# Residual sums through an identity product, the router's normalising on GpSimd, cosines from absolute angles, and a new order of pieces in the first phase of a decoder kernel

**Profile.** One profiled execution on the slowest core, in us unless ns is written; L12 is line 12 of the kernel. 1 busy time (PEld: TensorE's weight loads), 2 busy tenths in 40 slices (PEclk: granted clock), 3 DMA queues, 4 the chain that ended last, 5 costly groups with the idle time before them and its releaser, 6 DMA issues. The chain is left out here.

```text
span 3673.0 us, 57604 instructions
## 1 busy us (share of the span) xinstructions
PE 3190.3 (87%) x21302; PEld 2143.6 (58%) x21302; DVE 2443.8 (67%) x4877; ACT 1771.3 (48%) x3179; POOL 1193.8 (33%) x1868
## 2 busy tenths in 40 slices
PE   4788888888888888869999787789999999999996
PEld 2455555555555555446666555466666666666664
DVE  4588888887788887624211176577777777777774
ACT  3666666666666666311111032344554454545442
POOL 3344444444444444210000153123333332333222
PEclk8899999999999999879999999799999999999998
DMA  4866666666666666333333243434433433443330
GB/s 91 144 96 92 92 92 92 92 92 92 92 91 91 91 90 85 43 109 114 120 122 110 87 146 113 56 48 66 60 52 57 66 57 52 59 69 52 51 45 12
DMA packets 291101, 301.17 MB, mean 82 GB/s; under 512 B 35242, under 2 KB 278426, under 8 KB 290820
## 3 DMA queue, kind: packets, MB, share of 16 engines
q1 hardware_dynamic: 276420, 273.41, 44.9%
q0 software_dynamic: 6144, 15.68, 1.4%
q10 hardware_dynamic: 8256, 8.39, 0.7%
HBM read 95.51 MB, written 50.40 MB: 40 GB/s over the span
## 5 line engine op out<-in xcount | busy, mean ns | idle before, releaser
L492 DVE TENSOR_REDUCE xa_mx<-bank 128x2 f32<-128x512 f32 x1024 | 659.5, 686 | 234.7 <-PE bank L482 233.2
L596 ACT ACTIVATE xa_p<-bank 128x512 f32<-128x512 f32 x1024 | 577.6, 596 | 443.7 <-PE bank L586 440.9
L607 DVE SCALAR_TENSOR_TENSOR xa_p<-xa_p,bank 128x1024 f32<-128x1024 f32 x256 | 311.4, 1217 | 71.3 <-PE bank L575 49.6
L619 PE MATMUL bank<-xa_p,xa_v 128*32 128x256 f32 x4096 | 279.2, 391 | 18.6 <-DVE xa_p L607 18.6
L920 ACT ACTIVATE xa_p<-bank 128x384 f32<-128x384 f32 x512 | 231.7, 493 | 120.8 <-PE bank L908 72.2
L586 PE MATMUL bank<-xa_qs,xa_ks 99*128 99x256 bf16 x1024 | 196.0, 285 | 96.3 <-DMA xa_qs<-xa_row 38.3
L586 PE MATMUL bank<-ex_w,xa_ks 99*128 99x256 bf16 x1024 | 191.9, 280 | 72.3 <-ACT xa_p L596 37.9
L1935 POOL DMA_INDIRECT sa_y<-expert_out,sa_s x64 | 70.7, 1105 | 509.7 <-POOLq L1836 483.6
L1749 PE MATMUL bank<-ex_w,ex_h 128*128 128x256 f32 x1024 | 223.9, 379 | 1.0 <-issue 0.9
L1719 PE MATMUL bank<-ex_xt,ex_w 128*128 128x512 f32 x512 | 224.2, 596 | 0.7 <-ACT ex_xt L1710 0.7
L1730 ACT ACTIVATE ex_h<-bank,ex_b 128x512 f32<-128x512 f32 x64 | 44.0, 687 | 361.3 <-PE bank L1719 361.3
(11 more groups left out here) (282 smaller groups left out, 6806.3 us busy)
## 6 DMA issues: line engine op xcount, KB each, us to landing
ex_w<-ra_parts SPq DMA_DIRECT2D x384, 128.0 KB, 5.3
xa_ks<-xa_pk SPq DMA_DIRECT2D x384, 128.0 KB, 4.6
ex_w<-in_L_ffn_W SPq DMA_DIRECT2D x32, 1024.0 KB, 7.1
xa_qs<-xa_pq SPq DMA_DIRECT2D x192, 128.0 KB, 5.7
ex_w<-xa_pq SPq DMA_DIRECT2D x192, 128.0 KB, 6.7
ra_x<-in_x SPq DMA_DIRECT2D x32, 256.0 KB
xa_ctx<-in_ctx_t SPq DMA_DIRECT2D x64, 128.0 KB, 4.3
queue<-zeros ACTq DMA_DIRECT2D x4, 2048.0 KB, 8.1
```

What stands on the lines that cost most here:

```text
L492: c.nc.vector.tensor_reduce(c.xa.row_max[:, :, n], halves(c.banks[2 + n % 2]), AX.X, ALU.max).then_inc(s.max_taken, 1)
L596: c.nc.scalar.activation(c.xa.p_beside[:, n // 2 % 4, :, n % 2, :], halves(c.banks[n % 2]), ACT.Exp, scale=SCALE).then_inc(s.exp, 1)
L607: c.nc.vector.scalar_tensor_tensor(out=p, in0=p, scalar=1.0, in1=c.banks[bank][:, :].unsqueeze(1).broadcast_to([P, TC, 2 * S]), op0=ALU.mi ...
L619: m = c.nc.tensor.matmul(bank[WIDE * quad:WIDE * quad + WIDE, at + q0:at + S], v[:, kc, 4 * g + quad, :], p(4 * g + quad, kc), start=(kc = ...
```

**Old kernel.**

| what | value |
|---|---|
| median of three runs | 3676.26 us (3671.95 to 3680.55) |
| profiled execution | 3674.73 us |
| its span in the trace | 3673.0 us |
| TensorE, matmuls | 3190.3 us busy, 87% |
| VectorE | 2443.8 us busy, 67% |
| ScalarE | 1771.3 us busy, 48% |
| GpSimd | 1193.8 us busy, 33% |
| mean granted TensorE clock | 0.961 |

**Task.**

```python
# x: (32, 256, 256) float32, ctx_768: (32, 256, 192); 16 heads of 16
x = x + attention0(layernorm(x))
    # theta_q = xn / (1 + |w_q|) + b_q, theta_k likewise
    # index = round(theta * 1024 / 2pi) mod 1024; sin and cos of the grid angle
    # Q = [cos_q, sin_q], K = [cos_k, sin_k]; causal softmax(Q K^T / sqrt(32)) V, then out_w
x = x + cross_attention0(layernorm(x), ctx_768)
    # q, k, v with biases; clip(q k^T / 4, +-10000); softmax; @ Wo + bo
x = x + experts(layernorm(x))
    # 16 experts, the largest logit chooses, 512 slots for each expert
x = x + attention1(...); x = x + cross_attention1(...); x = x + fp4_feed_forward(...)
```

**Change tried.**

- Both residual sums of phase A leave VectorE. TensorE adds the residual into the projection's PSUM bank by a product with the identity (two more matmuls of 256 columns for each projection), and ScalarE copies the bank to SBUF.
- The router's normalising moves from VectorE to GpSimd.
- VectorE computes and wraps only one set of indices. ScalarE makes the cosine as sin(pi/2 - |angle|), where one sine over both halves stood before.
- Every piece of phase A has a new place in its engine's order; the last slot goes from 573 to 894 past the last sequence's start.
- The semaphore for the cross attention's sum is now raised in the last phase alone, so its counts lose B.

```diff
+def token_residual(c, bank, left, right, residual):
+
+    ps = c.banks[bank]
+    for tc in range(TC):
+        out = ps[:, tc * D:(tc + 1) * D]
+        c.nc.tensor.matmul(out, c.consts.ident[:, :], residual[:, tc, :], start=True, stop=False)
+        for k in range(KC):
+            m = c.nc.tensor.matmul(out, left[:, k, tc * P:(tc + 1) * P], right[:, k, :], start=False, stop=(k == KC - 1))
+    return m
+
...
-    token_matmuls(c, bank, c.ra.o_t, c.wa.Wo).then_inc(s.projected, 1)
+    token_residual(c, bank, c.ra.o_t, c.wa.Wo, c.ra.x[b % 4]).then_inc(s.projected, 1)
     c.bank_out[bank] = (s.added, b + 1)
 
 
-def dve_ra_add(c, bank, b):
-    s, r = c.ra.s, c.ra
-    c.dve.wait_ge(s.projected, b + 1)
-    c.dve.wait_ge(c.xa.s.added, b - 3)
-    c.nc.vector.tensor_tensor(r.x1[b % 4][:, :, :], halves(c.banks[bank]), r.x[b % 4][:, :, :], ALU.add).then_inc(s.added, 1)
+def act_ra_add(c, bank, b):
+
+    s = c.ra.s
+    c.act.wait_ge(s.projected, b + 1)
+    c.act.wait_ge(s.ended, b - 3)
+    c.nc.scalar.activation(c.ra.x1[b % 4][:, :, :], halves(c.banks[bank]), ACT.Copy).then_inc(s.added, 1)
...
-def dve_a_end(c, b):
+def pe_a_project(c, bank, b):
+    s = c.xa.s
+    c.pe.wait_ge(s.o_t, b + 1)
+    c.pe.wait_ge(c.ra.s.x1, b + 1)
+    c.pe.wait_ge(*c.bank_out[bank])
+    token_residual(c, bank, c.xa.o_t, c.wx.Wo, c.ra.x1[b % 4]).then_inc(s.projected, 1)
+    c.bank_out[bank] = (c.ra.s.ended, b + 1)
+
+
+def act_a_end(c, bank, b):
 
     s, r, par = c.ra.s, c.ra, b % 2
-    c.dve.wait_ge(s.x2_out[par], 16 * (b // 2))
-    c.dve.wait_ge(s.x1, b + 1)
-    c.dve.wait_ge(c.rt.s.ln, 4 * (b - 1))
-    dve_xa_add(c, 6, r.x1[b % 4], r.x2[par], b)
+    c.act.wait_ge(c.xa.s.projected, b + 1)
+    c.act.wait_ge(s.x2_out[par], 16 * (b // 2))
+    c.act.wait_ge(c.rt.s.xn, b - 1)
+    c.nc.scalar.activation(r.x2[par][:, :, :], halves(c.banks[bank]), ACT.Copy).then_inc(s.ended, 1)
 
 
 def sp_a_end(c, rows, b):
     s, par = c.ra.s, b % 2
-    c.sp.wait_ge(c.xa.s.added, b + 1)
+    c.sp.wait_ge(s.ended, b + 1)
...
-            m = dve.tensor_scalar(r.index[:, 1, n, k, :], ps[:, k, :], scale[:, k:k + 1], shift[:, k:k + 1], ALU.mult, ALU.add)
+            m = dve.tensor_scalar(r.index[:, n, k, :], ps[:, k, :], scale[:, k:k + 1], shift[:, k:k + 1], ALU.mult, ALU.add)
     m.then_inc(s.index, 1)
     c.dve.wait_ge(s.index, b + 1)
-    dve.tensor_scalar(r.index[:, 0], r.index[:, 1], LUT // 4, None, ALU.add).then_inc(s.wrapped, 1)
-    c.dve.wait_ge(s.wrapped, 2 * b + 1)
-    whole = r.index[:, :, :, :, :].rearrange("p a n c s -> p (a n c s)")
+    whole = r.index.rearrange("p n c s -> p (n c s)")
     dve.tensor_scalar(whole, whole, LUT - 1, None, ALU.bitwise_and).then_inc(s.wrapped, 1)
 
 
 def act_ra_sines(c, b):
-    s, r = c.ra.s, c.ra
-    c.act.wait_ge(s.wrapped, 2 * b + 2)
-    c.nc.scalar.activation(r.sine[:, :, :, :, :].rearrange("p a n c s -> p (a n c s)"),
-                           r.index[:, :, :, :, :].rearrange("p a n c s -> p (a n c s)"), ACT.Sin,
-                           bias=c.consts.minus_pi[:, 0:1], scale=2.0 * math.pi / LUT).then_inc(s.sine, 1)
+
+    s, r, act = c.ra.s, c.ra, c.nc.scalar
+    cosine, sine = (r.sine[:, a].rearrange("p n c s -> p (n c s)") for a in range(2))
+    index = r.index.rearrange("p n c s -> p (n c s)")
+    c.act.wait_ge(s.wrapped, b + 1)
+    act.activation(cosine, index, ACT.Abs, bias=c.consts.minus_pi[:, 0:1], scale=2.0 * math.pi / LUT).then_inc(s.sine, 1)
+    c.act.wait_ge(s.sine, 3 * b + 1)
+    act.activation(cosine, cosine, ACT.Sin, bias=c.consts.quarter[:, 0:1], scale=-1.0).then_inc(s.sine, 1)
+    act.activation(sine, index, ACT.Sin, bias=c.consts.minus_pi[:, 0:1], scale=2.0 * math.pi / LUT).then_inc(s.sine, 1)
...
-def dve_rt_normed(c, b):
-    s, r = c.rt.s, c.rt
-    c.dve.wait_ge(s.pow, b + 1)
-    c.dve.wait_ge(s.turned, b - 2)
-    c.dve.wait_ge(s.rows_out[b % 3], 32 * (b // 3))
+def pool_rt_normed(c, b):
+    s, r, x, pool = c.rt.s, c.rt, c.ra.x2[b % 2], c.nc.gpsimd
+    c.pool.wait_ge(s.pow, b + 1)
+    c.pool.wait_ge(s.turned, b - 2)
+    c.pool.wait_ge(s.rows_out[b % 3], 32 * (b // 3))
     for k in range(TC):
-        m = c.nc.vector.tensor_scalar(r.xn[b % 3][:, k, :], c.ra.x2[b % 2][:, k, :], r.mv[:, k, 0:1], r.rstd[:, k:k + 1],
-                                      ALU.subtract, ALU.mult)
-    m.then_inc(s.ln, 1)
+        m = pool.tensor_scalar(r.xn[b % 3][:, k, :], x[:, k, :], r.mv[:, k, 0:1], r.rstd[:, k:k + 1], ALU.subtract, ALU.mult)
+    m.then_inc(s.xn, 1)
...
-LAST_A = (B - 1) * SLOTS_A + 573
+LAST_A = (B - 1) * SLOTS_A + 894
...
 def pe_phase_a(c):
-        for b, k in due(n, SLOTS_A, 449, 2, H):
+        for b, k in due(n, SLOTS_A, 782, 2, H):
             pe_xa_score(c, b, k)
-        for b, _ in due(n, SLOTS_A, 491):
+        for b, _ in due(n, SLOTS_A, 826):
             pe_xa_turn_sums(c, b, 1)
-        for b, _ in due(n, SLOTS_A, 493):
+        for b, _ in due(n, SLOTS_A, 830):
             pe_xa_turn_out(c, b)
-        for b, k in due(n, SLOTS_A, 235, 2, H):
+        for b, k in due(n, SLOTS_A, 570, 2, H):
             pe_ra_score(c, b, k)
-        for b, k in due(n, SLOTS_A, 402, 2, H):
+        for b, k in due(n, SLOTS_A, 735, 2, H):
             pe_xa_max(c, b, k)
-        for b, _ in due(n, SLOTS_A, 441):
+        for b, _ in due(n, SLOTS_A, 769):
             pe_xa_turn_rows(c, 2, 2, b)
-        for b, _ in due(n, SLOTS_A, 306):
+        for b, _ in due(n, SLOTS_A, 641):
             pe_xa_turn(c, 6, b)
-        for b, _ in due(n, SLOTS_A, 310):
+        for b, _ in due(n, SLOTS_A, 649):
             pe_xa_queries(c, 6, c.wx, b)
-        for b, _ in due(n, SLOTS_A, 543):
+        for b, _ in due(n, SLOTS_A, 876):
             pe_rt_turn(c, 0, b)
...
 def act_phase_a(c):
-        for b, _ in due(n, SLOTS_A, 307):
+        for b, _ in due(n, SLOTS_A, 641):
             act_xa_xn_t(c, 6, b)
-        for b, k in due(n, SLOTS_A, 448, 2, H):
+        for b, k in due(n, SLOTS_A, 782, 2, H):
             act_xa_exp(c, b, k)
-        for b, k in due(n, SLOTS_A, 241, 2, H):
+        for b, k in due(n, SLOTS_A, 579, 1, H):
             act_ra_exp(c, b, k)
-        for b, _ in due(n, SLOTS_A, 444):
+        for b, _ in due(n, SLOTS_A, 771):
             act_xa_rows(c, 2, 2, b)
```

More of the change, by code:

```diff
@@ L171, in setup_constants @@
     k.zeros = c.sb("zeros", [P, D])
-    k.minus_pi, k.minus_clamp = c.sb("minus_pi", [P, 1]), c.sb("minus_clamp", [P, 1])
+    k.minus_pi, k.quarter, k.minus_clamp = (c.sb(n, [P, 1]) for n in ("minus_pi", "quarter", "minus_clamp"))
     k.pick = c.sb("pick", [6 * H, H, P], BF16)
@@ L693, in pe_xa_project @@
     token_matmuls(c, bank, c.xa.o_t, w.Wo).then_inc(s.projected, 1)
-    c.bank_out[bank] = (s.added, b + 1)
+    c.bank_out[bank] = (s.added, b - B + 1)
 def dve_xa_add(c, bank, residual, out, b):
@@ L714, in setup_rotary @@
     r.sine = c.sb("ra_sine", [P, 2, 2, KC, S])
-    r.index = r.sine[:, :, :, :, :].bitcast(I32)
+    r.index = r.sine[:, 1].bitcast(I32)
     r.parts = c.sb("ra_parts", [P, 2, 2, 2, KC, S], F16)
@@ L726, in setup_rotary @@
     s.xn_turned, s.xn_t, s.v_made, s.v = (c.sem("ra_" + n, B) for n in ("xnT", "xnt", "vproj", "v"))
-    s.index, s.wrapped, s.sine = c.sem("ra_idx", B), c.sem("ra_mod", 2 * B), c.sem("ra_sin", B)
+    s.index, s.wrapped, s.sine = c.sem("ra_idx", B), c.sem("ra_mod", B), c.sem("ra_sin", 3 * B)
     s.high, s.low = c.sem("ra_high", B), c.sem("ra_low", 4 * B)
@@ L732, in setup_rotary @@
     s.normed, s.o_turned, s.o_t = c.sem("ra_nrm", 4 * B), c.sem("ra_oT", B), c.sem("ra_ot", B)
-    s.projected, s.added = c.sem("ra_oproj", B), c.sem("ra_res", B)
+    s.projected, s.added, s.ended = c.sem("ra_oproj", B), c.sem("ra_res", B), c.sem("a_end", B)
     s.x1, s.x2_out = c.sem("x1_biased", B), c.pair("x2_out", 16 * B // 2)
@@ L1088, in dve_rt_stats @@
     s, r, dve = c.rt.s, c.rt, c.nc.vector
-    c.dve.wait_ge(c.xa.s.added, b + 1)
+    c.dve.wait_ge(c.ra.s.ended, b + 1)
     for k in range(TC):
@@ L1092, in dve_rt_stats @@
     m.then_inc(s.ln, 1)
-    c.dve.wait_ge(s.ln, 4 * b + 1)
+    c.dve.wait_ge(s.ln, 3 * b + 1)
+    c.dve.wait_ge(s.xn, b)
     for k in range(TC):
@@ L1293, in pe_phase_a @@
             pe_ra_turn_sums(c, b, 0)
-        for b, _ in due(n, SLOTS_A, 287):
+        for b, _ in due(n, SLOTS_A, 617):
             pe_ra_turn_sums(c, b, 1)
-        for b, _ in due(n, SLOTS_A, 291):
+        for b, _ in due(n, SLOTS_A, 622):
             pe_ra_turn_out(c, b)
-        for b, _ in due(n, SLOTS_A, 293):
+        for b, _ in due(n, SLOTS_A, 625):
             pe_ra_project(c, 6, b)
-        for b, _ in due(n, SLOTS_A, 280):
+        for b, _ in due(n, SLOTS_A, 613):
             pe_xa_keys(c, 6, c.wx, b)
-        for b, _ in due(n, SLOTS_A, 321):
+        for b, _ in due(n, SLOTS_A, 655):
@@ L1313, in pe_phase_a @@
             pe_rt_turn(c, 0, b)
-        for b, _ in due(n, SLOTS_A, 546):
+        for b, _ in due(n, SLOTS_A, 877):
             pe_rt_logits(c, 3, b)
-        for b, _ in due(n, SLOTS_A, 562):
```

(127 more changed lines are left out.)

36 lines of the change are left out of this document (18 added, 18 removed).

**Forecast.** TensorE's own work and waits were taken as the bound. Per sequence, 2 us of waits gone less 1.0 us of added products gave 1.0 us net, 32 us in all: 3644 us, range 3600 to 3692 us.

**After the run.** The changed kernel took 3544.2 us in the median (3541.41 to 3549.35, four runs) against 3674.11 us for the kernel before.

A forecast was written before the change was run, and what follows sets the result against it.

The forecast's parts named there:

- The bound: Steady part of phase A: TensorE is the closest bound, working about 39 us of a sequence's 45.3 us, idle about 6.
- the size of the waits that go: TensorE in phase A: 2 us of waits per sequence were expected to go, of 2.6 us counted.
- three waits: TensorE's waits in 9 sequences: maxima's rows' transfer 10.9 us, turned activations before queries 7.0 us, VectorE's normalised output 5.2 us.
- The measure: Distances in TensorE's order: turned rows to first score 8 to 13 slots, turn to queries 4 to 8.
- Products on TensorE: Phase A: four added identity matmuls of 128x256 float32 per sequence, 0.24 us each, cost 1.0 us.
- ScalarE and VectorE as expected: Phase A, per sequence: VectorE loses 3.5 of some 36 us, ScalarE gains 2.4 on 31; neither bounds the period.
- The fill: Start of phase A's pipeline: claimed to be hardly longer with the new order.
- The other side: Phase A: waits merely move, ScalarE being in both residual chains, and identity products are paid in full, 3708 us; slower 0.24.

**Why the prediction was wrong.**

**The main cause.** The new order of the pieces puts independent products of TensorE behind steps whose result has to travel through ScalarE or a transfer, so that TensorE works where it waited before. With the order alone, and no work moved, the kernel took 3562.04 us against 3674.5 us, 112 of the 130 us. Moving one projection ahead of one waiting score in the kernel before gave 29 us. Taking such products away at four places of TensorE's order in the changed kernel cost 157 us, of which the refilled waits themselves are some 67 us (2.1 us in each of 32 sequences) and the rest came with them at other places. TensorE's idle time fell from 6.35 to 1.9 us a sequence by the change.

**The bound was read rightly.** The prediction took TensorE's own work and its waits for what counts, and it said that the gain had to come from shorter waits. Both hold.

**The step that failed is the size of the waits that go.** The prediction expected 2 us of waits per sequence to go, and priced that against 1 us of added products. Measured were 4.45 us of idle time gone (6.35 less 1.9). It counted three waits, together 2.6 us, and these went whole: for the transfer of the maxima's rows, for the turned input of the queries and for VectorE's normalised output. It left out the second longest, TensorE's wait for ScalarE's copy of the turned router input, 13.7 us in 13 sequences or 1.05 us each. Filling that wait alone gave the 29 us above. Some 0.8 us remain, from small waits that it left out too, for the exponentials, the clip and the mask. The large wait that it left out, in the kernel before, 500 to 1100 us (total us, times, longest us):

```profile
PE bank L586 <- ACT rt_xnt L1131: 13.7, 13, 1.2
```

**The measure was wrong too.** The prediction compared distances in slots, 8 against 13 and 4 against 8. A slot is a place in the order and may hold nothing, or 2 us of products. For the turned rows the time to the first score stayed at 3.6 to 3.8 us; what changed was how much of it TensorE worked, 2.7 us before and all of it after.

**Products on TensorE: mis-sized.** The prediction took a record of 0.24 us for a product and came to 1.0 us for the four identity products. But a float32 product stands as two records. From its start to the next instruction the projection with its identity products takes 2.63 us in the kernel after (985.56 to 988.19 us), and without them 1.83 us in the kernel before with the projection one slot earlier (1015.18 to 1017.01 us). That makes 0.8 us for two, about 1.6 us for the four. Yet TensorE's busy time rose by 0.15 us a sequence only, from 39.8 to 39.95 us, so its other products took about 1.4 us less. Why was not separated; the granted clock of the stretch rose from 0.99 to 1.00, and TensorE waited some 5 times a sequence instead of 10. The sum then is: 4.45 us of idle time less and 0.15 us of work more are the 4.3 us by which a sequence got shorter. Nor would the kernel be faster without the identity products. With the two sums back on VectorE it took 3555.1 us, 11 us more by the medians: TensorE was busy 1.0 us less a sequence and idle 1.4 us more, most of all for VectorE's clip, 17.1 us in 14 sequences against 6.7 us.

**ScalarE and VectorE as expected, and of little weight.** The absolute pass was priced at half of the 2.0 us sine; the three passes of 1024 elements took 1.16, 1.15 and 1.13 us. VectorE's work fell from 37.0 to 32.1 us a sequence, more than the 3.5 us forecast. Of that 1.66 us come from its normalising of the attention input, which no longer runs beside GpSimd's subtractions and fell from 1337 to 507 ns an instruction. The order did that, and the prediction didn't see it. With this meeting alone taken out of the kernel before, by one place of GpSimd's order, the kernel gained 10 us. The router's normalising back on VectorE left the time at 3542.22 us: on which of the two engines it runs has no effect in the changed kernel.

The Trainium skill's page "Perfetto Trace Analysis", section "Optimizing Scalar/DVE Operations", warns that moving work between VectorE and GpSimd might not help because they share an SBUF read port. The run with the normalising put back, 3542.22 us against 3544.2 us, agrees that it didn't help; that the port is the reason, no run here shows.

**The fill.** The prediction held the pipeline's fill to be hardly longer. It is shorter: the first sequence reaches its router sum at 198.4 us instead of 218.9 us, 20.5 us of the gain. With the order alone it was 195.9 us, so this too is the order's.

**The other side.** The prediction's strongest way to a slower kernel was that the waits only move, since ScalarE now stands in both residual chains, and that the identity products are paid in full: 3708 us. With the new order it didn't come. With the moved work in the old order the kernel took 3813.12 us, 139 us more than before and 105 us above that figure, though VectorE was relieved. TensorE's waits had a smaller part in it than its work: per sequence its idle time rose by 1.2 us and its busy time by 3.0 us, at a granted clock of 0.95 against 0.99.

**What stays open.** The order alone gives 112 us, and the rest of 18 us is the moved work's in the new order. It goes with VectorE: with the order alone TensorE's two longest waits were for VectorE's clip, 26.7 us in 14 sequences, and in the changed kernel 6.7 us. The sums have 11 us of it by the medians, the normalising none. The cosine from absolute angles wasn't run by itself; what is left over, about 7 us, isn't shown to be its own. The order's 112 us are not split among its waits or among the engines whose orders changed, as one place was isolated in the kernel before, and four together in the kernel after. How much of it is the granted clock's wasn't separated either.

**What to carry to other kernels.**

- Where engines run static orders, go through the list of waits of the fullest engine row by row. For each, ask which piece that needs nothing of the awaited result can stand there. Measure what fills the gap in us, not in places of the order.
- Moved work and the order go together: the same moves cost 139 us at the places chosen for them in the old order and gave 18 us in the new one. Judge neither in the other's absence.
- Each engine works through its order and blocks at the first piece that isn't ready. A piece put later on one engine so holds up everything behind its consumer on the next engine, as the closing copy here, which then held a bank.

**What the runs showed of the hardware.**

- A VectorE instruction can stretch to the length of the GpSimd instruction beside it. VectorE's normalising of 128x256 float32 took 1337 ns beside GpSimd's subtractions of 128x512 from float32 (1.17 us each), and 507 ns once GpSimd's place was altered. Two of each started nearly together (GpSimd's at 978.34 us, VectorE's at 978.38 us) and took 2.31 us on GpSimd and 2.52 us on VectorE. GpSimd's own instruction hardly changed (1175 ns with the meeting, 1167 ns without). Nor was every VectorE instruction slowed: at the altered place the subtractions ran beside VectorE's clip, which reads PSUM and SBUF and took 1.22 us as before. The Trainium skill's page "SBUF — State Buffer", section "SBUF: two separate sides", says that the two engines share a port pair as an exclusive lock, held for a whole instruction by whichever starts first, and that of VectorE's instructions only those in a two-port mode or with two SBUF inputs take it; the stretch of 0.83 us agrees with such a lock. In which mode the normalising ran, no run here shows.
- The normalising of the router's input took 406 ns an instruction on VectorE and 1224 ns on GpSimd, three times as long.
- TensorE's granted clock fell for one projection in the kernel before. The projection of the attention's output, behind the 1.02 us wait, took 3.40 us there instead of 1.89 us. The granted clock of that stretch, between the one ahead of it and the one behind (same columns as the windows above), was 0.54, near the lower of the two levels, 1.2 GHz of 2.4:

```profile
984.00:987.00 3.00, 1.97 (x13) 1.20 (x14) 2.87 (x6) 1.76 (x4) 0.00 (x0) 0.98 0.68 143
987.20:990.60 3.40, 3.40 (x12) 2.75 (x10) 0.38 (x1) 1.10 (x3) 0.00 (x0) 0.54 1.12 182
990.60:993.00 2.40, 2.40 (x31) 1.68 (x29) 2.15 (x8) 0.60 (x1) 0.00 (x0) 1.00 1.15 140
```

  TensorE had waited four times in the 8 us before, between 0.47 and 1.02 us each. That the waits made the clock fall is not shown: the same 1.02 us wait stood ahead of the projection at 526.85 us, which took 1.89 us:

```profile
526.62 0.39 PE L586 MATMUL bank<-xa_qs,xa_ks 99*128 99x256 bf16 x2 [1.02 <-ACT rt_xnt L1131]
526.85 1.89 PE L453 MATMUL bank<-wa_o,ra_ot 128*128 128x256 f32 x8
```

  Over 500 to 1100 us the median of that product's records was 379 ns and the longest 634 ns, and in the kernel after none was over 380 ns.
